# A GRU with an int8 layer: weights in row order, biases spread by TensorE, pair 1's products among pair 0's, b_hn in PSUM for the last two steps

**Profile.** One profiled execution on the slowest core, in us unless ns is written; L12 is line 12 of the kernel. 1 busy time (PEld: TensorE's weight loads), 2 busy tenths in 40 slices (PEclk: granted clock), 3 DMA queues, 4 the chain that ended last, 5 costly groups with the idle time before them and its releaser, 6 DMA issues.

```text
span 660.8 us, 10603 instructions
## 1 busy us (share of the span) xinstructions
PE 646.1 (98%) x3423; PEld 364.8 (55%) x3454; DVE 506.2 (77%) x1106; ACT 152.8 (23%) x338; POOL 301.2 (46%) x366
## 2 busy tenths in 40 slices
PE   7999999999999999999999999999999999999996
PEld 4655555555655655555655655655555655655543
DVE  6679778777777887778787777887778787786676
ACT  6522212121221312212121221312212121211111
POOL 1882434553543644434553543644435543532224
PEclk9999999999999999999999999999999999999999
DMA  8620111021111102011020111102111020121111
GB/s 293 256 65 0 33 33 49 23 58 32 40 39 48 48 16 64 32 32 48 19 60 32 37 42 48 48 16 64 32 32 48 16 64 32 34 63 33 33 32 49
DMA packets 18960, 33.64 MB, mean 51 GB/s; under 512 B 3072, under 2 KB 4224, under 8 KB 18944
## 3 DMA queue, kind: packets, MB, share of 16 engines
q1 hardware_dynamic: 18784, 33.24, 17.1%
q10 hardware_dynamic: 160, 0.20, 0.1%
HBM read 25.03 MB, written 8.39 MB: 51 GB/s over the span
## 4 chain that ended last, share of the span: by engine, by line
PE 93%; DMA 2%; POOL 2%; issue 1%; SPq 1%; DVE 1%; ACT 0%; DVEq 0%
PE ps_rz L899 34%; PE ps_gi_rz L1002 20%; PE ps_n L906 16%; PE ps_gi_n L1002 9%; PE ps_ffn L923 4%; PE ps_gi_d L1002 3%; PE ps_hT L886 2%; PE ps_gi_rz L878 2%; PE ps_hT L915 1%; POOL wih L355 1%; DMA bias_rows<-biases 1%; DMA wih<-W_ih 1%; PE ps_gi_n L878 1%; PE ps_gi_rz L930 1%; SPq L279 0%
## 5 line engine op out<-in xcount | busy, mean ns | idle before, releaser
L899 PE MATMUL ps_rz<-whh_rz,hT 128*64 128x512 f32 x1024 | 233.8, 598 | 0.0
L422 POOL TENSOR_TENSOR zh<-rz,h 128x256 f32<-128x256 f32 x64 | 46.9, 732 | 310.7 <-ACT rz L511 310.7
L899 PEld LDWEIGHTS ps_rz<-whh_rz,hT 128*64 128x64 f32 x1024 | 67.8, 136 | 133.1 <-issue 110.0
L906 PE MATMUL ps_n<-whh_n,hT 128*64 128x256 f32 x1024 | 121.4, 379 | 0.0
L906 PEld LDWEIGHTS ps_n<-whh_n,hT 128*64 128x64 f32 x1024 | 73.5, 137 | 64.3 <-issue 36.5
L511 ACT ACTIVATE rz<-ps_rz 128x512 f32<-128x512 f32 x64 | 38.2, 597 | 244.8 <-DVE ps_rz L807 244.8
L807 DVE TENSOR_TENSOR ps_rz<-ps_rz,gi 128x512 f32<-128x512 f32 x64 | 44.8, 699 | 46.1 <-PE ps_rz L899 46.1
L471 ACT ACTIVATE hT<-ps_hT 128x256 f32<-128x256 f32 x64 | 24.5, 384 | 122.0 <-PE ps_hT L886 122.0
L1002 PE MATMUL ps_gi_rz<-wih_hi,x_hi 128*128 128x512 f32 x112 | 49.9, 445 | 0.0
L517 ACT ACTIVATE ps_n<-ps_n 128x256 f32<-128x256 f32 x64 | 23.6, 368 | 111.9 <-DVE ps_n L825 111.9
L350 POOL TENSOR_TENSOR x_lo<-x_raw,x_hi 128x512 fp32r<-128x512 f32 x31 | 40.0, 1291 | 12.6 <-ACT x_hi L460 12.6
(11 more groups left out here) (165 smaller groups left out, 1088.7 us busy)
## 6 DMA issues: line engine op xcount, KB each, us to landing
x_raw<-x_cols SPq DMA_DIRECT2D x31, 256.0 KB, 2.5
x_tok<-x SPq DMA_DIRECT2D x62, 128.0 KB, 2.6
out<-y_tok SPq DMA_DIRECT2D x61, 128.0 KB, 2.3
wih<-W_ih SPq DMA_DIRECT2D x12, 256.0 KB, 6.1
whh_rz<-W_hh_rz SPq DMA_DIRECT2D x4, 512.0 KB, 8.9
whh_n<-W_hh_n SPq DMA_DIRECT2D x2, 512.0 KB, 9.8
bias_rows<-biases SPq DMA_DIRECT2D x1, 768.0 KB, 6.8
x_raw<-x_cols SPq DMA_DIRECT2D x2, 128.0 KB, 3.3
```

What stands on the lines that cost most here:

```text
L422: pool.tensor_tensor(zh[:], rz[:, HALF:RZ], h[:, s % 2], ALU.mult).then_inc(zh_ready, 1)
L899: last = pe.matmul(ps_rz[half * B:(half + 1) * B, :], hT[:, slot, 2 * j + kh], whh_rz[:, i, half * RZ:(half + 1) * RZ], start=(i == 0), st ...
L906: last = pe.matmul(ps_n[half * B:(half + 1) * B, 0:HALF], hT[:, slot, 2 * j + kh], whh_n[:, i, half * HALF:(half + 1) * HALF], start=(i == ...
```

**Starting point.**

- time, median of 3 runs: 662.4 us (661.65 to 663.17)
- the profiled execution: its own time, its span: 662.6 us, 660.8 us
- TensorE (PE) busy: 646.1 us, 98% of the span
- VectorE (DVE), GpSimd (POOL), ScalarE (ACT) busy: 506.2, 301.2, 152.8 us
- chain of work that ended last: PE 93%, DMA 2%, POOL 2%
- DMA in the first two of 40 slices: 293 and 256 GB/s; 51 GB/s over the span
- granted TensorE clock: full in all 40 slices

**Computes.**

```python
def cell(h, x):                       # h: [64, 512], x: one step of [64, 64, 512]
    gi = x @ W_ih + b_ih              # [64, 1536]
    gh = h @ W_hh + b_hh
    i_r, i_z, i_n = jnp.split(gi, 3, axis=-1)
    h_r, h_z, h_n = jnp.split(gh, 3, axis=-1)
    r = jax.nn.sigmoid(i_r + h_r)
    z = jax.nn.sigmoid(i_z + h_z)
    n = jnp.tanh(i_n + r * h_n)
    return (1.0 - z) * n + z * h
...
q, in_scale = per_token_quant_int8(hs)    # absmax / 127, round, clip
acc = jnp.einsum('bsk,nk->bsn', q, weight, preferred_element_type=jnp.int32)
y = x + (acc.astype(jnp.float32) * in_scale * w_scale[:, 0] + bias).astype(jnp.float16)
```

**Patch.**

- Arrays in DRAM: `W_ih` and `W_hh` become 512 rows of 1536 values (6 KB) each, in place of an array with one row for each partition; `whh_n` is then read in runs of 2 KB in place of 4 KB.
- Biases: in place of 128 equal rows (768 KB) that follow `h0` in SyncE's queue, two rows (12 KB) come first in ScalarE's queue. TensorE spreads them over the partitions into two banks ahead of the first input products (`spread_biases`), with both rz biases summed there, and VectorE copies them out in the middle of its splitting. GpSimd's addition of the rz biases goes.
- ScalarE computes one sigmoid before its first copy, so that the table it loads first is the sigmoid's.
- The load of pair 1's input comes after piece 3 of the weights (before: after piece 9), its split after piece 4. Pair 1's products, 24 in a row before, come in threes among pair 0's from piece 5 on (`second_gi`). Filler products ahead of the first piece: 4 in place of 7.
- In steps 62 and 63 two products with `ident` put b_hn into `ps_n` first (`hn_bias`), and VectorE leaves out its addition.
- At the end the stores of steps 60 and 61 are issued ahead of those of step 63.

```diff
-def gru_int8_kernel(nc, x_cols, x, h0, W_ih, W_hh_rz, W_hh_n, biases, weight_t, w_scale, ffn_bias, out):
+def gru_int8_kernel(nc, x_cols, x, h0, W_ih, W_hh, biases, weight_t, w_scale, ffn_bias, out):
...
-        bias_rows = sb("bias_rows", [P, 2, 3 * HALF])
-        bias_rzn, bias_hh = bias_rows[:, 0], bias_rows[:, 1]
-        bias_hn = bias_hh[:, RZ:]
+        bias_all = sb("bias_all", [P, 4 * HALF])
+        bias_rzn, bias_hn = bias_all[:, 0:3 * HALF], bias_all[:, 3 * HALF:]
...
+        bias_rows = gi[0:2, 1].rearrange("p t c -> p (t c)")
...
-        WARM = 7
+        WARM = 4
...
+        def has_bias_in_psum(t):
+
+            return isinstance(t, int) and t >= T - 2
...
             for piece, (k, i) in enumerate(PIECES):
-                sp.dma_start(wih[:, i, k], W_ih[:, (i * K + k) * RZ:(i * K + k + 1) * RZ]).then_inc(wih_loaded[piece], 16)
+                sp.dma_start(wih[:, i, k], W_ih[k * P:(k + 1) * P, i * RZ:(i + 1) * RZ]).then_inc(wih_loaded[piece], 16)
                 if piece == 1:
                     load_x0(1)
-                if piece == 9:
+                if piece == 3:
                     load_x(1, 1)
             sp.wait_ge(wih_loaded[7], 16)
             sp.dma_start(h[:, 0], h0[:]).then_inc(h0_loaded, 16)
-            sp.dma_start(bias_rows[:].rearrange("p v c -> p (v c)"), biases[:]).then_inc(biases_loaded, 16)
             for i in range(K):
-                sp.dma_start(whh_rz[:, i], W_hh_rz[:, i * N0:(i + 1) * N0]).then_inc(whh_rz_loaded[i], 16)
+                sp.dma_start(whh_rz[:, i], W_hh[i * P:(i + 1) * P, 0:N0]).then_inc(whh_rz_loaded[i], 16)
             for j in range(2):
-                sp.dma_start(whh_n[:, 2 * j:2 * j + 2].rearrange("p k n -> p (k n)"),
-                             W_hh_n[:, 2 * j * RZ:(2 * j + 2) * RZ]).then_inc(whh_n_loaded[j], 16)
+                sp.dma_start(whh_n[:, 2 * j:2 * j + 2],
+                             W_hh[2 * j * P:(2 * j + 2) * P, N0:].rearrange("(k p) n -> p k n", p=P)).then_inc(whh_n_loaded[j], 16)
...
-            for i, semaphore in enumerate((tail0_y_ready, tail1_y_ready)):
-                sp.wait_ge(semaphore, 1)
-                for half in ((0, 1) if i == 0 else (0,)):
-                    sp.dma_start(out_steps[T - 2 + i, :, half * HALF:(half + 1) * HALF], tail_y[HEADS[half], i]
-                                 ).then_inc(tail_stored, 16)
+            sp.wait_ge(tail0_y_ready, 1)
+            for half in range(2):
+                sp.dma_start(out_steps[T - 2, :, half * HALF:(half + 1) * HALF], tail_y[HEADS[half], 0]
+                             ).then_inc(tail_stored, 16)
             sp.wait_ge(last_y_ready, 1)
             sp.dma_start(out_steps[T - 4], y_tok[0:B, 0]).then_inc(tail_stored, 16)
+            sp.wait_ge(tail1_y_ready, 1)
+            sp.dma_start(out_steps[T - 1, :, 0:HALF], tail_y[HEADS[0], 1]).then_inc(tail_stored, 16)
...
-            pool.wait_ge(biases_loaded, 16)
-            pool.tensor_tensor(bias_rzn[:, 0:RZ], bias_rzn[:, 0:RZ], bias_hh[:, 0:RZ], ALU.add
-                               ).then_inc(biases_ready, 1)
...
+            act.dma_start(bias_rows, biases[:]).then_inc(biases_loaded, 16)
+            act.wait_ge(ones_ready, 1)
+            act.activation(inv_wide[:, 0:1], ones[:, 0:1], ACT.Sigmoid).then_inc(table_ready, 1)
...
-                if piece == 9:
+                if piece == 4:
                     split_x_hi(1, 1)
...
+                        act.wait_ge(last_y_ready, 1)
+                        act.dma_start(out_steps[T - 3], y_tok[B:P, 0]).then_inc(tail_stored, 16)
                         act.wait_ge(tail1_y_ready, 1)
                         act.dma_start(out_steps[T - 1, :, HALF:], tail_y[HEADS[1], 1]).then_inc(tail_stored, 16)
-                        act.wait_ge(last_y_ready, 1)
-                        act.dma_start(out_steps[T - 3], y_tok[B:P, 0]).then_inc(tail_stored, 16)
...
+                if piece == 2:
+                    dve.wait_ge(biases_spread, 2)
+                    dve.tensor_copy(bias_all[:, 0:RZ], ps_rz[:]).then_inc(biases_ready, 1)
+                    dve.tensor_copy(bias_all[:, RZ:], ps_n[:]).then_inc(biases_ready, 1)
...
-            for i in (2, 0, 1):
+            for i in range(3):
...
                     dve.wait_ge(n_done, t + 1)
-                    dve.tensor_tensor(gate, ps_n[:, 0:HALF], bias_hn, ALU.add
-                                      ).then_inc(hn_b_ready, 1)
-                    dve.wait_ge(hn_b_ready, t + 1)
-                    dve.wait_ge(rz_ready, t + 1)
-                    dve.tensor_tensor(gate, gate, rz[:, 0:HALF], ALU.mult).then_inc(r_hn_ready, 1)
+                    if has_bias_in_psum(t):
+                        dve.wait_ge(rz_ready, t + 1)
+                        dve.tensor_tensor(gate, ps_n[:, 0:HALF], rz[:, 0:HALF], ALU.mult).then_inc(r_hn_ready, 1)
+                    else:
+                        dve.tensor_tensor(gate, ps_n[:, 0:HALF], bias_hn, ALU.add
+                                          ).then_inc(hn_b_ready, 1)
+                        dve.wait_ge(hn_b_ready, t + 1)
+                        dve.wait_ge(rz_ready, t + 1)
+                        dve.tensor_tensor(gate, gate, rz[:, 0:HALF], ALU.mult).then_inc(r_hn_ready, 1)
...
+            def hn_bias(t_next):
+
+                pe.wait_ge(h_ready, t_next)
+                for half in range(2):
+                    pe.matmul(ps_n[half * B:(half + 1) * B, 0:HALF], ident[:, half * B:half * B + 1].broadcast_to([P, B]), bias_hn,
+                              start=True, stop=False)
+
+            def h_products(slot, first, biased=False):
...
-                                         start=(i == 0), stop=(i == K - 1))
+                                         start=(i == 0 and not biased), stop=(i == K - 1))
...
+            def second_gi(n):
+
+                k, i = n // 2, n % 2
+                if n == 0:
+                    pe.wait_ge(x_lo_ready, 1)
+                for part, (xs, ws) in enumerate(PARTS):
+                    last = pe.matmul((ps_ffn, ps_gi_d)[i][:], xs[:, 1, k], ws[:, k, i * RZ:(i + 1) * RZ],
+                                     start=(k == 0 and part == 0), stop=(k == K - 1 and part == 2))
+                if k == K - 1:
+                    last.then_inc(gi_done[i], 1)
+
+            def spread_biases():
+
+                def rows_of(bank_, cols, vec, first, final):
+
+                    for half in range(2):
+                        last = pe.matmul(bank_[half * B:(half + 1) * B, cols], ident[0:2, half:half + 1].broadcast_to([2, B]),
+                                         vec, start=first, stop=final)
+                    return last
+
+                in_rz, in_n = slice(0, RZ), slice(RZ, 3 * HALF)
+                hh_rz, hh_n = slice(3 * HALF, 3 * HALF + RZ), slice(3 * HALF + RZ, 6 * HALF)
+                pe.wait_ge(ident_ready, 1)
+                pe.wait_ge(biases_loaded, 16)
+                rows_of(ps_rz, slice(0, RZ), bias_rows[:, in_rz], True, False)
+                rows_of(ps_rz, slice(0, RZ), bias_rows[:, hh_rz], False, True).then_inc(biases_spread, 1)
+                rows_of(ps_n, slice(0, HALF), bias_rows[:, in_n], True, True)
+                rows_of(ps_n, slice(HALF, RZ), bias_rows[:, hh_n], True, True).then_inc(biases_spread, 1)
+
             pe.wait_ge(warm_ready, 1)
             for _ in range(WARM):
                 pe.matmul(ps_ffn[:], warm[:, 0:P], warm[:], start=True, stop=True)
+            spread_biases()
...
+                if 5 <= piece < 11:
+                    second_gi(piece - 5)
...
-            gi_matmuls(1, 1, 0, range(K))
-            gi_matmuls(1, 1, 1, range(K))
+            second_gi(6)
+            second_gi(7)
...
+                    if is_step(t, 0):
+                        pe.wait_ge(biases_ready, 2)
+                    h_products(s, is_step(t, 0), has_bias_in_psum(t))
...
+                    if isinstance(t, int) and has_bias_in_psum(t + 1):
+                        hn_bias(t + 1)
...
-        "W_ih": by_partition(*gate_columns(L0_cond_W_ih)),
-        "W_hh_rz": np.ascontiguousarray(np.concatenate([hh0, hh1], axis=2).transpose(1, 0, 2)).reshape(128, -1),
-        "W_hh_n": by_partition(hhn),
+        "W_ih": np.concatenate(gate_columns(L0_cond_W_ih), axis=2).reshape(d, 3 * d),
+        "W_hh": np.concatenate([hh0, hh1, hhn], axis=2).reshape(d, 3 * d),
```

More of the change, by code:

```diff
@@ L138, in gru_int8_kernel @@
         biases_ready, ffn_w_ready = sem("biases_ready"), sem("ffn_w_ready")
+        biases_spread, table_ready = sem("biases_spread"), sem("table_ready")
         wih_hi_ready, wih_lo_ready = sem("wih_hi_ready"), sem("wih_lo_ready")
@@ L495, in _ @@
             split_t_hi(T3, 1)
-            act.wait_ge(biases_ready, 1)
+            act.wait_ge(biases_ready, 2)
             for half, tile in enumerate((bias_first, bias_step)):
@@ L562, in _ @@
                                   ).then_inc(wih_lo_ready, 1)
-            dve.wait_ge(biases_ready, 1)
+            dve.wait_ge(biases_ready, 2)
```

(11 more changed lines are left out.)

**Estimate beforehand.** The prediction took TensorE as running without a gap through the 60 middle steps, so only start and end count. Gains of 0.4 (start), 0.0 (b_hn) and 0.7 (stores) summed to 1.1 us, giving 661.3 us, between 660.0 and 662.5.

**Effect.** Change in run time: +0.18%.

The kernel became slower: 663.42 us median (662.74 to 664.09) against 661.89 us before, a ratio of 1.0018 (95% interval 1.0011 to 1.0024). The profiled execution took 664.07 us with a span of 662.2 us; before it was 662.6 and 660.8 us.

The account below looks back on a forecast made before the run.

Parts of the forecast that it names:

- b_hn in PSUM: End, steps 62 and 63: 0.44 us of DVE leaves the chain, two products cost about 0.2 us each time; net 0.0 to 0.2 us.
- the stores: End of the kernel: the last issue no longer stands behind that of step 63; the end comes about 0.7 us earlier.
- Step 0 begins within half a microsecond of 22.68.: Start: TensorE nearly full from 10.09 us; mixing the pairs fills gaps of 1 us at most, later pieces held back 0.85 us.
- The named way to the slower side: Ahead of step 0: earlier load and split of x delay piece 5 onward, TensorE idles 3.5 us more, 664.8 us; slower: chance 0.10.
- The table load and the idle time for h: Step 0: ScalarE loses the 1.28 us table load; TensorE's 0.47 us idle for h can be won, counted as 0.4 us.
- The steps between: The 60 steps between start and end: TensorE runs without a gap, the change touches nothing, the start's gain carries to the end.

**Why the prediction was wrong.**

The forecast was 661.3 us (660.0 to 662.5), a gain of 1.1 us from three terms: 0.4 us at the start, 0.0 to 0.2 us from b_hn in PSUM, 0.7 us from the stores. The kernel took 663.42 us, 1.0018 of before (1.0011 to 1.0024). In size that is still a change within 0.2%, to which the forecast gave a chance of 0.46; but it went the other way.

- **Main cause: the spread of the biases by TensorE, which had no term in the sum.** Its products use 2 of the 128 rows; they hold TensorE from 3.28 to 8.6 us and leave it at its slow level, so that the 14 input products behind them start 0.43 us apart in place of 0.23. Step 0 began at 25.53 us, 2.85 us later than before. With the spread alone undone step 0 began at 22.18 us and the kernel took 660.7 us, 0.997 of before. With as many products of 128 rows (ones) in its place step 0 began at 22.57. So of the 3.35 us between 25.53 and 22.18, 2.96 went with the level of the clock. The other 0.39 was not the time of the extra products: with them TensorE still waited 0.53 us for a piece of the weights, which came that much later.
- **"Step 0 begins within half a microsecond of 22.68."** This was the step that failed. I counted input products at the spacing of the kernel before, gave the products of the spread no time, and didn't ask at which clock level they would leave TensorE. Step 0 came 2.85 us later. Without the spread it came at 22.18, at the edge of that half microsecond.
- **The slow level goes with the 2-row products in either place.** Ahead of the input products they did not bring the fast level, not even behind seven 128-row fillers in the execution profiled. Placed behind the input products of the fourth piece, where TensorE ran at the fast level, their last passes saw the granted clock fall to 0.50 for about 7 us; that kernel was the slowest (665.47 us, 1.0056). Moving the spread there is no cure. No run separates the few rows from the values in them (biases and an identity against ones), so that part of the cause is not shown. The Trainium skill ("TensorE: Matmul & The Clock Gate", "What's actually happening") says that the throttled state is the default and that activity releases it. The trace agrees that it starts slow (fillers 0.43 us apart from 1.47 us on), and adds that a TensorE busy by the profile's own measure can stay slow or fall back.
- **The named way to the slower side, the earlier load and split of pair 1's input, was not it.** The forecast priced it at 3.5 us of idle TensorE ahead of step 0; in the changed kernel TensorE had no gap there. With that part undone the kernel still took 663.45 us, 1.0012 of before; step 0 came 0.67 us earlier, with about three slow products fewer.
- **The table load and the idle time for h: right, a little small.** From the first product of step 0 to its transposes it took 8.79 us before and 8.18 after, 0.61 us for the 0.4 counted; the idle 0.47 us for h is gone. No run undid the table load or GpSimd's part alone, so their shares are not shown.
- **b_hn in PSUM: wrong sign.** I took two products of 0.1 us each. A product of plain fp32 operands is two passes of TensorE in these traces (the 16 passes of 1.73 us that I read as 16 products are eight), so there are four of 0.145 us, 0.58 us in front of each step, and 0.43 us with the 0.15 by which the next group is shorter. VectorE's chain gave about as much back in step 62 (9.15 us to step 63 with the passes, 9.19 without them) and nothing in step 63, where the fillers of 3.56 us still stand last, as foreseen. With the part undone alone the stretch from step 62 to TensorE's last product was 0.40 us shorter.
- **The stores: right, mis-sized.** From VectorE's last instruction to the end of the span it took 3.76 us before (657.04 to 660.8) and 2.67 after (659.53 to 662.2): 1.09 us for the 0.7 counted. Of that 0.59 us is the last issue, which no longer waits behind another; from the last issue to the end it took 3.14 us before and 2.64 after, which was not counted. No run undid the stores alone.
- **The steps between: untouched to 0.15 us, as said.** From the transposes of step 0 to step 62's lead it took 602.78 us before and 602.63 after.

The sum, by the two profiled executions: +2.85 (start of step 0) - 0.61 (end of step 0) - 0.15 (loop) + 0.40 (b_hn) - 1.09 (stores) = +1.40 us, the difference of the spans. The 0.15 us of the loop is unexplained.

**What to carry to other kernels.**

Price every product that a change puts on TensorE, in passes as the trace counts them, and at the clock level of the place where it stands. Here products of 2 rows at the start took 5.3 us of TensorE and left the next 14 products at about half speed; loading the same biases by DMA in the shape that is needed brought step 0 forward by 3.35 us. Where such products can't be avoided, see first what the spacing behind them becomes. The last filler or product of TensorE decides whether a shorter VectorE chain at the end is worth anything.

**What the hardware showed.**

- The slow level doesn't show in the granted-clock column at the start: it reads 1.00 from 8.60 us on in the changed kernel while the products are 0.43 us apart. The "full in all 40 slices" of the kernel before hides it in the same way: its seven fillers at 1.47 us are 0.43 us apart. Where the level fell in the middle of a trace, the column showed 0.50, the 1.2 GHz level of the two (1.2 and 2.4 GHz), beside the same 0.43 us. At the start, go by the spacing.
- The Trainium skill ("TensorE: Matmul & The Clock Gate", "Wait — 56ns, not 53.3ns?") gives 426.7 ns from start to start for products of 512 columns at 1.2 GHz and 215.7 ns at 2.4 GHz. The traces here agree with the first (427 ns). At the fast level the bf16 fillers at the end agree with the second (16 of them in 3.63 us, the last taking 0.38: 217 ns apart), while the input products stand 227 ns apart; for those the measured figure counts.
- The slow spacing ended at different times in kernels with the same TensorE program up to there: at 14.3 us with pair 1's input loaded early, at 13.0 us with it late. With seven fillers ahead of the spread the times fell into two groups 2 us and more apart. The two short executions show a mean granted clock of 0.997, the others 0.999 or 1.000; over a span of 659.7 us that would be a fall to half for about 4 us, by my estimate. It fits a level that had risen before the spread and fell in it, but no trace shows it.
- With 128-row products in place of the spread TensorE waited 0.83 us in step 0 for `whh_n`, which stands behind 768 KB of biases in the queue. The kernel before and the run with the spread undone have the same order and no such wait, so the place in the queue alone doesn't make it.
